# Mixture-of-experts stage: up projection with the weights as the loaded operand, interleaved with the down projection of an earlier block

## The diff under test

In the up projection the weights become the loaded operand and the turned tokens the moving one, so that the hidden values arrive with the hidden dimension on the partitions and need no transposes: 48 matmuls of 128 columns for 12 of 512. ScalarE writes the gelu to `hh` and then the first part `hT[..0..]` from `hh`; VectorE makes the second part from `hh`. TensorE's step t holds the up projection of block t+2 (LEAD) and the down projection of block t, alternating by one of eight slices. Tokens are turned three blocks ahead, and gathered five ahead (three before). The number of buffers stays.

```diff
-        hT = [SX[:, t, F:2 * F].bitcast(F16).rearrange("p (a k) -> p a k", a=2) for t in range(2)]
+        hT = [SX[:, t, F:2 * F].bitcast(F16).rearrange("p (u a c k) -> p u a c k", u=2, a=2, c=4) for t in range(2)]
-        HTp = [banks[:, 4 + s, :] for s in range(2)]
...
 TensorE
-            def turn_hidden(t, par): ...
+            def up_start(t):
                 pe.wait_ge(xt_lo, t + 1)
                 if not isinstance(t, int) or t > 1:
                     pe.wait_ge(gelu_done, 2 * (t - 1))
+            def up(v, par, k):
+                u = k // 4
+                for c in range(DC):
+                    at = (2 * c + u) * 2 * PIECE + k % 4 * P
+                    for n, (wa, xa) in enumerate(PRODUCTS):
+                        last = mm(UP[par][u][:, k % 4 * P:(k % 4 + 1) * P], W16[:, bass.ds(v + (at + wa * PIECE), P)],
+                                  xgT[:, par, xa, c, :], start=k % 4 == 0 and c == 0 and n == 0,
+                                  stop=c == DC - 1 and n == 2, skip_group_check=True)
+                if k % 4 == 3:
                     last.then_inc(up_full, 1)
+            def down_start(t):
+                if not isinstance(t, int) or t > 0:
+                    pe.wait_ge(y_done, t)
+            def down(t, v, par, k):
+                if k % 4 == 0:
+                    pe.wait_ge(h_lo, 2 * t + k // 4 + 1)
+                at = (4 + k // 2) * 2 * PIECE + k % 2 * D
+                for n, (ha, wa) in enumerate(PRODUCTS):
+                    last = mm(Y[:, 0:D], hT[par][:, k // 4, ha, k % 4], W16[:, bass.ds(v + (at + wa * PIECE), D)],
+                              start=k == 0 and n == 0, stop=k == F // P - 1 and n == 2)
+                if k == F // P - 1:
+                    last.then_inc(y_full, 1)
+            def step(t, j, g):
+                more = not isinstance(t, int) or t + LEAD < BLOCKS
+                if not isinstance(t, int) or t + LEAD + 1 < BLOCKS:
+                    turn_tokens(t + LEAD + 1, (j + LEAD + 1) % GROUP, g + (j + LEAD + 1) // GROUP)
+                now = expert_of(t)
+                if more:
+                    then = expert_of(t + LEAD)
+                    up_start(t + LEAD)
+                down_start(t)
                 for k in range(F // P):
+                    if more:
+                        up(then, (j + LEAD) % 2, k)
+                    down(t, now, j % 2, k)
...
 ScalarE
             def gelu(t, par):
                 for u in range(2):
+                    of = slice(u * 512, (u + 1) * 512)
                     act.wait_ge(up_full, 2 * t + u + 1)
+                    if not isinstance(t, int) or t > 1:
+                        act.wait_ge(h_lo, 2 * (t - 2) + u + 1)
+                    A(hh[:, par, of], UP[par][u], ACT.Gelu, scale=1 / (X_SCALE * W_SCALE)).then_inc(gelu_done, 1)
+                    act.wait_ge(gelu_done, 2 * t + u + 1)
                     if u == 0 and (not isinstance(t, int) or t > 1):
                         act.wait_ge(y_full, t - 1)
+                    A(hT[par][:, u, 0].rearrange("p c k -> p (c k)"), hh[:, par, of], ACT.Copy, scale=H_SCALE).then_inc(h_hi, 1)
+            def step(t, par):
+                if not isinstance(t, int) or t + 1 < BLOCKS:
+                    take_xgT(t + 1, 1 - par)
+                gelu(t, par)
...
 VectorE
-            def take_hT(t, par):
+            def second_parts(t, par):
                 for u in range(2):
+                    dve.wait_ge(h_hi, 2 * t + u + 1)
+                    V.scalar_tensor_tensor(hT[par][:, u, 1].rearrange("p c k -> p (c k)"), hh[:, par, u * 512:(u + 1) * 512], H_SCALE,
+                                           hT[par][:, u, 0].rearrange("p c k -> p (c k)"), ALU.mult, ALU.subtract).then_inc(h_lo, 1)
...
+            def step(t, j, g):
+                ahead = lambda n: not isinstance(t, int) or t + n < BLOCKS
+                if ahead(AHEAD):
+                    rows_to_gather(t + AHEAD, (j + AHEAD) % GROUP, g + (j + AHEAD) // GROUP)
+                if ahead(LEAD + 1):
+                    take_xgT(t + LEAD + 1, (j + LEAD + 1) % 2)
+                rows_to_add(t, j % 2)
+                if ahead(LEAD):
+                    second_parts(t + LEAD, j % 2)
+                take_y(t, j % 2)
```

More of the change, by code:

```diff
@@ L57 @@
 GROUP = 4
-FULL = (BLOCKS - 3) // GROUP
 TABLE = -(-BLOCKS // GROUP) * GROUP
-AHEAD = 3
-assert FULL * GROUP + AHEAD == BLOCKS
+AHEAD = 5
+LEAD = 2
+LOOPED = (BLOCKS - AHEAD) // GROUP
 LIST_ROWS = E * LIST + 8 * P
@@ L305, in bass_xattn_moe @@
         up_full, gelu_done = sem("up_in_psum"), sem("gelu_done")
-        ht_full, ht_hi, ht_lo = sem("hidden_turned"), sem("hidden_first_part"), sem("hidden_second_part")
+        h_hi, h_lo = sem("hidden_first_part"), sem("hidden_second_part")
         y_full, y_done = sem("down_in_psum"), sem("y_done")
@@ L602, in _, with step @@
             for t in range(AHEAD):
-                gather(t, t, 4 * B + t)
-            def group(g):
-                for j in range(GROUP):
[L607 to L614, removed]
+                gather(t, t % GROUP, 4 * B + t)
+            def step(t, j):
+                gather(t + AHEAD, (j + AHEAD) % GROUP, 4 * B + AHEAD + 2 * t)
+                add_rows(t, j, 4 * B + AHEAD + 2 * t + 1)
+            for t in range(GROUP):
+                step(t, t)
+            with pool.Fori(1, LOOPED) as g:
+                for j in range(GROUP):
+                    step(g * GROUP + j, j)
+            for t in range(LOOPED * GROUP, BLOCKS - AHEAD):
+                step(t, t % GROUP)
+            for t in range(BLOCKS - AHEAD, BLOCKS):
                 add_rows(t, t % GROUP, 4 * B + t + BLOCKS)
@@ L851, in turn_tokens, with expert_of @@
                 last.then_inc(xt_full, 1)
-            def up(t, par):
-                v = pe.value_load(exw[0:1, bass.ds(t, 1)], min_val=0, max_val=(E - 1) * 2 * EW)
+            def expert_of(t):
+                return pe.value_load(exw[0:1, bass.ds(t, 1)], min_val=0, max_val=(E - 1) * 2 * EW)
+            def up_start(t):
                 pe.wait_ge(xt_lo, t + 1)
@@ L857, in up @@
                     pe.wait_ge(gelu_done, 2 * (t - 1))
[L858 to L863, removed]
-                    last.then_inc(up_full, 1)
@@ L865, in up @@
[L865 to L875, removed]
@@ L877, in down @@
-            def down(t, par):
-                v = pe.value_load(exw[0:1, bass.ds(t, 1)], min_val=0, max_val=(E - 1) * 2 * EW)
-                for k in range(F // P):
[L880 to L898, removed]
-            turn_tokens(0, 0, 0)
-            up(0, 0)
-            turn_tokens(1, 1, 0)
+            def up(v, par, k):
[7 more added lines that the diff above has]
+                if k % 4 == 3:
+                    last.then_inc(up_full, 1)
@@ L903, in _ @@
+            turn_tokens(0, 0, 0)
+            for t in range(LEAD):
+                turn_tokens(t + 1, t + 1, 0)
+                v = expert_of(t)
+                up_start(t)
+                for k in range(F // P):
+                    up(v, t, k)
             for j in range(GROUP):
                 step(j, j, 0)
-            with pe.Fori(1, FULL) as g:
+            with pe.Fori(1, LOOPED) as g:
                 for j in range(GROUP):
                     step(g * GROUP + j, j, g)
-            for t in range(FULL * GROUP, BLOCKS):
-                step(t, t % GROUP, FULL, turn=t + 2 < BLOCKS, more=t + 1 < BLOCKS)
+            for t in range(LOOPED * GROUP, BLOCKS):
+                step(t, t % GROUP, t // GROUP)
@@ L1064, in gelu @@
                 for u in range(2):
+                    of = slice(u * 512, (u + 1) * 512)
                     act.wait_ge(up_full, 2 * t + u + 1)
-                    if u == 0 and (not isinstance(t, int) or t > 1):
-                        act.wait_ge(ht_full, 2 * (t - 1))
-                    A(hh[:, par, u * 512:(u + 1) * 512], UP[par][u], ACT.Gelu, scale=1 / (X_SCALE * W_SCALE)).then_inc(gelu_done, 1)
-            def take_hT(t, par):
-                for u in range(2):
-                    act.wait_ge(ht_full, 2 * t + u + 1)
+                    if not isinstance(t, int) or t > 1:
+                        act.wait_ge(h_lo, 2 * (t - 2) + u + 1)
+                    A(hh[:, par, of], UP[par][u], ACT.Gelu, scale=1 / (X_SCALE * W_SCALE)).then_inc(gelu_done, 1)
+                    act.wait_ge(gelu_done, 2 * t + u + 1)
                     if u == 0 and (not isinstance(t, int) or t > 1):
                         act.wait_ge(y_full, t - 1)
-                    A(hT[par][:, 0, u * 512:(u + 1) * 512], HTp[u], ACT.Copy, scale=H_SCALE).then_inc(ht_hi, 1)
-            take_xgT(0, 0)
[L1078 to L1084, removed]
+                    A(hT[par][:, u, 0].rearrange("p c k -> p (c k)"), hh[:, par, of], ACT.Copy, scale=H_SCALE).then_inc(h_hi, 1)
[3 more added lines that the diff above has]
+                gelu(t, par)
+            take_xgT(0, 0)
             step(0, 0)
             step(1, 1)
-            with act.Fori(1, (BLOCKS - 3) // 2) as s:
```

(27 more changed lines are left out.)

## The program it belongs to

```python
    x = x + xattn(layernorm(x), ctx)              # x: (4, 1024, 256), float32
    logits = x_flat @ router_w + router_b         # x_flat = layernorm(x), 4096 x 256
    top_w, top_idx = top_k(softmax(logits), 2)
    comb = sum(top_w[..., None] * one_hot(top_idx, 8), axis=1)
    for e in range(8):
        h = gelu(x_flat @ expert_up[e].T)         # 256 -> 1024
        out_e = h @ expert_down[e].T              # 1024 -> 256
        output = output + comb[:, e:e + 1] * out_e
    x = x + output
```

## The kernel as it stood

| | before |
| --- | --- |
| time, median of 3 runs | 1006.41 us (1003.54 to 1007.04) |
| span of the profiled execution | 1006.1 us |
| TensorE busy | 889.0 us (88%), 100% of 560 to 900 us |
| TensorE's mean granted clock | 0.947 over the span, 1.00 from 560 to 900 us |
| ScalarE busy, 700 to 800 us | 40.63 us of 100 |
| VectorE busy, 700 to 800 us | 36.62 us of 100 |
| GpSimd busy, 700 to 800 us | 48.24 us of 100 |

### Its profile

The page is one execution under the profiler, slowest core; times in us unless marked ns, Lnnn a source line. Parts: engine busy times, 40 slices in busy tenths (PEclk is TensorE's granted clock), DMA queues, the critical chain, the costliest instruction groups (busy, mean ns, idle before and its releaser), DMA issues.

```text
span 1006.1 us, 27516 instructions
## 1 busy us (share of the span) xinstructions
PE 889.0 (88%) x8198; PEld 659.1 (66%) x8199; DVE 540.7 (54%) x1295; ACT 514.4 (51%) x1243; POOL 456.9 (45%) x601
## 2 busy tenths in 40 slices
PE   6799999899898999899302999999999999999996
PEld 4577777666676767667201777777777777777774
DVE  5677777766678677866471333333333333333332
ACT  4577777566665767666331344444444444444442
POOL 1024443267324653376383444444444444444442
PEclk9899999999998999899555999999999999999999
DMA  4122122121221222212460222222222222222220
GB/s 140 38 59 64 55 73 66 50 53 51 85 65 37 58 74 72 64 28 68 159 209 16 39 44 38 42 41 35 44 42 40 42 39 42 39 42 41 42 39 8
DMA packets 55520, 57.36 MB, mean 57 GB/s; under 512 B 19072, under 2 KB 47616, under 8 KB 54432
## 3 DMA queue, kind: packets, MB, share of 16 engines
q1 hardware_dynamic: 39696, 38.46, 13.1%
q0 software_dynamic: 15760, 18.05, 11.3%
HBM read 37.28 MB, written 18.03 MB: 55 GB/s over the span
## 4 chain that ended last, share of the span: by engine, by line
PE 57%; issue 21%; POOL 13%; DVE 5%; DMA 2%; ACT 1%; POOLq 1%; SPq 0%; DVEq 0%; ACTq 0%
PE banks L862 18%; PE banks L888 18%; PE banks L874 6%; POOL list_dram L522 5%; PE banks L680 4%; POOL W L537 2%; PE banks L710 2%; POOL W L536 2%; PE banks L693 2%; PE banks L850 2%; POOL xr L508 1%; PE banks L670 1%; PE banks L726 1%; PE banks L652 1%; DMA out_dram<-lo,ids 1%
## 5 line engine op out<-in xcount | busy, mean ns | idle before, releaser
L888 PE MATMUL banks<-W,SX 128*128 x1704 | 197.7, 273 | 1.1 <-DVE SX L1397 1.1
L862 PE MATMUL banks<-W,lo 128*128 x852 | 197.1, 381 | 1.3 <-DVE lo L1390 1.3
L942 ACT ACTIVATE SX<-banks,mx 128x154 f32<-128x154 f32 x512 | 163.4, 391 | 66.3 <-DVE mx L1127 65.8
L680 PE MATMUL banks<-W 128*128 (+2 forms) x384 | 175.7, 548 | 5.3 <-issue 3.5
L888 PEld LDWEIGHTS banks<-W,SX 128*128 128x128 f16 x1704 | 166.6, 98 | 20.1 <-issue 1.3
L498 POOL TENSOR_TENSOR gate<-gate 128x1 f32<-128x1 f32 x158 | 73.2, 464 | 208.9 <-DVE lo L1403 181.3
L1075 ACT ACTIVATE SX<-banks 128x512 f16<-128x512 f32 x142 | 77.2, 595 | 170.9 <-PE banks L874 170.9
L862 PEld LDWEIGHTS banks<-W,lo 128*128 128x128 f16 x852 | 83.7, 98 | 87.5 <-issue 4.0
L1068 ACT ACTIVATE SX<-banks 128x512 f32<-128x512 f32 x142 | 84.8, 597 | 95.1 <-PE banks L862 95.1
L597 POOL DMA_INDIRECT out_dram<-lo,ids x71 | 113.4, 1597 | 43.0 <-issue 41.0
L1127 DVE TENSOR_REDUCE mx<-banks 128x3 f32<-128x462 f32 (+1 forms) x192 | 110.5, 576 | 41.4 <-PE banks L680 39.0
(11 more groups left out here) (133 smaller groups left out, 1160.2 us busy)
## 6 DMA issues: line engine op xcount, KB each, us to landing
W<-experts_dram SPq DMA_DIRECT2D x32, 256.0 KB
SX<-experts_dram SPq DMA_DIRECT2D x6, 1024.0 KB, 6.6
xt<-x_dram SPq DMA_DIRECT2D x16, 256.0 KB
xr<-x_dram SPq DMA_DIRECT2D x32, 128.0 KB, 2.7
out_dram<-x SPq DMA_DIRECT2D x32, 128.0 KB
n_dram<-n SPq DMA_DIRECT2D x32, 128.0 KB
vp<-experts_dram SPq DMA_DIRECT2D x2, 1024.0 KB, 8.6
vp<-W SPq DMA_DIRECT2D x20, 102.0 KB, 2.3
```

The source lines that it names most:

```text
L680: mm(SC[g % SLOTS][:, 0:w * SK], qT[:, c, par, :], KB[:, bass.ds((p // BATCH_PAIRS) * COLS + (c * HALF + h * SK), w * SK)], start=True, st ...
L862: last = mm(UP[par][u], xgT[:, par, xa, c, :], W16[:, bass.ds(v + (at + wa * PIECE), PIECE)], start=c == 0 and n == 0, stop=c == DC - 1 an ...
L888: last = mm(Y[:, 0:D], hT[par][:, ha, k * P:(k + 1) * P], W16[:, bass.ds(v + (at + wa * PIECE), D)], start=k == 0 and n == 0, stop=k == F ...
L942: last = A(SX[:, par, head * SK:(head + 1) * SK], SC[g % SLOTS][:, h * SK:(h + 1) * SK], ACT.Exp, bias=mx[:, head:head + 1], scale=-1.0)
```

## A guess before measuring

TensorE's matmuls plus serial waits were to bound each step: 2.7 + 2.62 + 3.2 = 8.5 us, 2.2 more than before, about 152 us over 69 steps. Sum about 1160 us, 8 in 10 between 1120 and 1215.

## Timing with the edit

| | before | after |
| --- | --- | --- |
| time, median | 1006.72 us (1003.54 to 1009.67) | 1283.66 us (1278.92 to 1284.28) |
| span of the profiled execution | 1006.1 us | 1282.2 us |
| TensorE busy, 700 to 800 us | 100% | 70% |
| granted clock, 700 to 800 us | 1.00 | 0.83 |

What follows compares the result with a forecast made beforehand.

Steps and rivals of the forecast that it cites:

- The direction: Whole kernel: slower than before, chance 0.94; faster 0.05, within half a per cent 0.01.
- the ring of waits: Between expert-stage steps: hT's two buffers and VectorE's order put copies, gelu, second part and Y in series, some 3.2 us.
- the price of a step's matmuls: TensorE's matmuls in each expert-stage step: 2.7 us for the up projection and 2.62 us for the down projection.
- The clock: TensorE at the pauses between steps: its clock was not expected to fall; if it did, time above the range.
- The matmuls themselves: Up projection in the expert stage: as many columns streamed in four times as many matmuls, 2.7 us a block.
- The other side: Expert stage if the copy need not wait for the step's end: 71 blocks at 5.5 us, ending at about 950 us.

## Review

### Why the prediction failed in its time

The prediction was 1160 us (1120 to 1215); the kernel took 1283.66 us. The direction and the ring of waits were right. What failed is the price of a step's matmuls, 2.7 us up and 2.62 down: they took 7.04 us, because the clock, which the prediction had holding, falls at nearly every pause. A second term, the register instructions of TensorE's program, was left out as well and lies hidden beneath the first.

**The ring of waits: right.** I had read from the program that the copy for block t+2 must wait for the end of step t (two buffers of `hT`), that VectorE takes `Y` only behind both second parts of block t+2, and that the next step's matmuls wait for `Y`. I put the time from the last matmul of a step to the first of the next at 3.2 us. It measured 3.16 us (915.36 to 918.52), of which 2.94 us are idle. With VectorE's two operations exchanged and nothing else the kernel took 1140.36 us instead of 1283.66. This ring is the main cause of the loss: it is on the path in every step, by itself and by what it does to the clock. This exchange alone gives back 143 of the 277 us.

**The clock: the step that failed.** "I don't expect TensorE's clock to fall at these pauses" was wrong; the prediction did say that the time would lie above its range if it fell. The granted clock falls to 0.50, that is to 1.2 GHz, about when the pause ends, and stays there for some 3.3 us; a slice (six matmuls of the up projection or three of the down projection) takes 0.64 us in place of 0.33, and the step's matmuls 7.04 us in place of the 5.3 I had summed. That is 1.7 us a step, some 1.57 of it the clock and the rest the start behind a pause: about 117 us over 69 steps, nearly the whole gap between 1160 and 1284. The Trainium skill, page "TensorE: Matmul & The Clock Gate", section "HAM oscillation — how this bites in real kernels", describes a kernel in which a wait between groups of matmuls makes each group begin at the lowered clock; the trace agrees, 0.50 in the first 3.3 us of the steps seen here. That it is the pause and not the new form of matmul was tried: with 24 useless matmuls added behind the token transposes, which filled the later part of the pause, the clock stayed at 1.00, and the kernel took 1247.26 us in its one run, 36 us less with more work in it.

Mending the clock alone would not have given the 117 us back, as the register instructions wait beneath it. Steps with the whole ring show this, from the changed kernel and from the same kernel without register work in TensorE's expert stage (fixed addresses, no loads of the expert number), in which the first steps kept the full clock:

| one step, us | clock at 1.00 | clock fallen |
| --- | --- | --- |
| without register work | 8.60 (one step) | 10.2 |
| with register work, the changed kernel | 9.85 (one step, from 560.70) | 10.2 |

The step of 9.85 us as the chain of waits of the changed kernel has it (start us, us, what), and windows around it (length, TensorE busy and matmuls, granted clock, DMA share, GB/s):

```profile
560.70 0.74 PE banks L867 x6
...
570.55 0.82 PE banks L867 x6
```

```profile
560.00:570.00 10.00, 6.89 (x74) 1.00 0.06 15
570.00:574.00 4.00, 3.45 (x27) 0.57 0.19 18
```

With neither, a step takes about what the prediction said, 8.60 us against 8.5. Either term alone makes it longer, by 1.6 or 1.25 us, and both together by no more than the clock alone. An estimate from the step of 9.85 us: 69 steps of 3.55 us more than before would have ended near 1250 us, above my range too.

There was a stretch in the trace before that I passed over. TensorE's timeline in the start-up of the kernel before (start us, us, ..., the idle time ahead in brackets), then windows of 4 us (length, TensorE busy and matmuls, granted clock, DMA share, GB/s):

```profile
19.44 1.97 PE L670 MATMUL banks<-xnT,wq_sb 128*128 128x256 f32 x8 [1.96 <-issue]
...
29.98 10.25 PE L652 MATMUL banks<-vp,sel 128*128 128x204 bf16 x80 [5.12 <-issue]
```

```profile
20.00:24.00 4.00, 4.00 (x20) 1.00 0.00 0
...
28.00:32.00 4.00, 2.02 (x12) 0.58 0.00 0
32.00:36.00 4.00, 4.00 (x27) 0.56 0.01 4
```

Behind a pause of 5.12 us TensorE ran at a mean of 0.58 and 0.56, though it was fully busy again in the second of these windows; behind one of 1.96 us the clock had stayed at 1.00. A pause of 3 us lies between the two, so these rows don't settle it, but the low clock should have had a price and a chance of its own in the range.

**The matmuls themselves: right in size, wrong as a bound on the step.** I put the up projection in its new form at 2.7 us. At full clock, and with nothing else in the way, six of its matmuls take 0.335 us, so 2.68 us a block. The Trainium skill, page "TensorE: Matmul & The Clock Gate", section "Wait — 56ns, not 53.3ns?", gives 55.8 ns for such a matmul at 2.4 GHz and 107 ns at 1.2 GHz; the trace agrees, 0.335/6 = 56 ns and 0.64/6 = 107 ns.

**The other side, about 950 us if the matmuls ran without a gap: wrong by what it left out.** With the order exchanged, and even with a second bank for `Y` (1139.18 us), a block took 8.2 us on average, because TensorE could not get through its register instructions in time: two loads of the expert number ahead of each step, some 0.75 us from the start of one to the next, and 48 instructions for the addresses of 72 matmuls, 0.124 us apart. With the addresses fixed as well (each block then multiplies with the first expert's weights) the kernel took 978.86 us. In the changed kernel as it stands this limit is hidden: without any register work it took 1271.25 us, 12 us less.

The account of one step: 6.30 us before, less 0.87 for the hidden transposes, plus 0.09 for the up projection (2.68 against 2.59), plus 2.94 for the pause, plus some 0.16 for the start behind it, plus some 1.57 for the low clock, is 10.2 us. 69 steps of 3.90 us more are 269 of the 277 us measured; the other 8 us were not taken apart.

### What to carry to other kernels

When work is moved ahead by as many steps as a buffer has copies, the new writer waits for the old reader of the same step; look for the in-order engine whose next instruction then holds up an unrelated result, here `Y` behind the second parts. Price a new pause of TensorE twice: its length, and the matmuls behind it at half the clock. Look in the trace for the longest pause that left the clock alone and the shortest that lowered it, and where the new one lies between, give both a chance. And many small matmuls at register addresses have a second limit beside their columns: count the register instructions, not only the columns. Two limits can lie one beneath the other; then taking away either one gains little (here 12 us without the register work, and 36 us with the clock held up by added matmuls).

### What the runs showed of the hardware

- In the changed kernel a pause of 2.94 us, with 0.22 us of transposes just before it, went with a stretch at 1.2 GHz in 68 of 69 steps. With four buffers of `hT` in place of two, and pauses of some 2.1 us, the clock fell in 52 of 69 steps and held in the others. With VectorE's two operations exchanged, and pauses of 1.2 us on average, it fell in 9 of 69 (mean 0.97 to 1.00).
- The fall need not come at the pause's end: in the kernel without register work, with the same ring, TensorE had been at work again for some 1.1 us in the step shown before it came.
- TensorE's register instructions start 0.124 us apart (median), and 48 of them stand among the 72 matmuls of a step. A pair of slices, nine matmuls of 128 and 256 columns, then takes 0.75 us or more where the array alone needs 0.66. With matmuls added in the pause the pairs ran at 0.66 us for 3.65 us and then at 0.74 to 0.77, as the register instructions had run ahead beneath the added matmuls.
- A load of the expert number into a register, with the small instructions behind it, took some 0.75 us of TensorE's sequence. Two of them left 1.6 us between the token transposes and the next matmul (908.34 to 909.93 with VectorE's order exchanged, 906.57 to 908.19 with matmuls added that wait for no `Y`). With fixed addresses between the matmuls the same two loads left 0.06 us, as they ran beneath the matmuls of the step before.
- With VectorE's order exchanged the trace named a gelu as the releaser of that matmul, which the program does not wait for; in the same place with the added matmuls the gap behind the gelu was 0.63 us and not 0.27. A releaser that no wait of the program names is to be distrusted.
